# Products of du and B made with tokens on the partitions for seven steps of the last two state loops

## The edit

In block 6 the steps with p = 4 and 6 of the second half, and in block 7 those with p = 3, 5 of the first and 3, 5, 7 of the second, get their product in another way. TensorE transposes du (and once for each block the rows of B), ScalarE copies them out, multiplies each 128x128 part of du by one column of B, and TensorE transposes the products back into PSUM, where VectorE's scan reads them. The slots of q, k and the softmax in the arena hold the copies. The routing that ran in banks SB6 and TB7 moves to HB and FB5, and `turn_back` of the last block waits for it. Ahead of the expert loop the marks and token numbers are bf16 (two parts for a token), the experts' numbers are computed before the marks, the weights of tiles 2 and 3 wait for the first normalized rows, and one mask operation is dropped.

```diff
+TURNED = {6: ((), (4, 6)), 7: ((3, 5), (3, 5, 7))}
+FIRST_WEIGHTS = 2
...
             def drive(g):
+                if g in TURNED_STEPS:
+                    return
...
-                dve.wait_ge(sems["dbu"], g + 1)
+                if g in TURNED_STEPS:
+                    first_bank = SB6
+                    dve.wait_ge(sems["dbu_turn"], TURNED_STEPS.index(g) + 1)
+                else:
+                    first_bank = DB
+                    dve.wait_ge(sems["dbu"], dbu_upto(g + 1))
...
+            def turned_products(b, t):                      # ScalarE
+                h = t // STEPS
+                if (b, h) not in TURNED_HALVES:
+                    return
+                k = TURNED_HALVES.index((b, h))
+                if t == STEPS * h + 1:
+                    act.wait_ge(sems["du_turn"], k + 1)
+                    if (b, h - 1) not in TURNED_HALVES:
+                        act.activation(b_rows, bank[:, TB7, :].rearrange("p (j n) -> p j n", j=QB), ACT.Copy)
+                    act.activation(du_rows, bank[:, SB6, :].rearrange("p (j n) -> p j n", j=QB), ACT.Copy) \
+                        .then_inc(sems["du_rows"], 1)
+                    act.wait_ge(sems["du_rows"], k + 1)
+                for p in TURNED[b][h]:
+                    for state in range(2):
+                        if t == STEPS * h + 2 * p - 4 + state:
...
+                            for j in range(QB):
+                                last = act.activation(dbu_by_row[m % 2][:, state, j], du_rows[:, j], ACT.Copy,
+                                                      scale=b_rows[:, j, n:n + 1])
+                            last.then_inc(sems["dbu_rows"], 1)
...
             def beside(b, t):                               # ScalarE
...
+                    turned_products(b, t)
                     weights(b, t)
                     tail(b, 0, t)
...
+            def turned_products(b, t):                      # TensorE
...
+                if t == STEPS * h:
...
+                    pe.wait_ge(sems["du"], 2 * b + h)
...
+                    for j in range(QB):
+                        last = pe.transpose(bank[:, SB6, P * j:P * j + P], du[:, h, P * j:P * j + P], ident[:])
+                    last.then_inc(sems["du_turn"], 1)
+                for p in TURNED[b][h]:
+                    if t == STEPS * h + 2 * p - 2:
...
+                        for state in range(2):
+                            pe.wait_ge(sems["dbu_rows"], 2 * m + state + 1)
+                            for j in range(QB):
+                                last = pe.transpose(bank[:, SB6 + state, P * j:P * j + P], dbu_by_row[m % 2][:, state, j], ident[:])
+                        last.then_inc(sems["dbu_turn"], 1)
...
-                mm(bank[:, SB6, :], center[:], x3[:, k]).then_inc(sems["r_cen"], 1)
+                mm(bank[:, HB, :], center[:], x3[:, k]).then_inc(sems["r_cen"], 1)
...
+                if c == BLOCKS - 1:
+                    pe.wait_ge(sems["xrow"], SEQS - 1)
...
+            dve.tensor_reduce(expert_f, past, AX.X, ALU.add).then_inc(sems["experts"], 1)
             routed(dve.tensor_tensor(place, place, onehot, ALU.mult))
+            dve.wait_ge(sems["experts"], 1)
+            dve.tensor_scalar(expert_of[:], expert_f, float(E - 1), None, ALU.min).then_inc(sems["experts"], 1)
...
-            routed(dve.scalar_tensor_tensor(reached, tile_id[:].unsqueeze(1).to_broadcast([P, G, NT + 1]), float(-P),
-                                            row_f.unsqueeze(2).to_broadcast([P, G, NT + 1]), ALU.mult, ALU.add))
-            routed(dve.tensor_scalar(reached, reached, 0.0, None, ALU.is_ge))
+            routed(dve.tensor_tensor(reached, row_f.unsqueeze(2).to_broadcast([P, G, NT + 1]),
+                                     tile_rows[:].unsqueeze(1).to_broadcast([P, G, NT + 1]), ALU.is_ge))
...
             dve.wait_ge(sems["mark_mm"], 1)
+            routed(dve.tensor_copy(listed, bank[:, 0, 0:NT]))
+            routed(dve.scalar_tensor_tensor(listed, bank[:, 0, NT:2 * NT], float(P), listed, ALU.mult, ALU.add))
...
-                last = mm(bank[:, 0, 0:NT], mark[:, g], in_tile[:, g], g == 0, g == G - 1)
+                last = mm(bank[:, 0, 0:2 * NT], mark16[:, g], parts16[:, g].rearrange("p a n -> p (a n)"), g == 0, g == G - 1)
...
+                if FIRST_WEIGHTS <= i < AHEAD_WEIGHTS:
+                    sp.wait_ge(sems["nrow"], i - FIRST_WEIGHTS + 1)
```

More of the change, by code:

```diff
@@ L106, in build @@
     LAST = BLOCKS * STEPS
+    TURNED_STEPS = [STEPS * b + PAIRS * h + p for b in TURNED for h in range(HALVES) for p in TURNED[b][h]]
+    TURNED_HALVES = [(b, h) for b in TURNED for h in range(HALVES) if TURNED[b][h]]
     assert D == P and T == 512 and HALVES == 2
@@ L122, in build @@
         eminus = sb("eminus", [P, E])
-        token1 = sb("token1", [P, G])
+        token1 = sb("token1", [P, G, 2])
         earlier = sb("earlier", [P, P])
@@ L127, in build @@
         tile_id = sb("tile_id", [P, NT + 1])
+        tile_rows = sb("tile_rows", [P, NT + 1])
         eps_ln = sb("eps_ln", [P, 1])
@@ L204, in build @@
         nst = sq1
+        du_rows, b_rows, dbu_by_row = qs.rearrange("p (j n) -> p j n", j=QB), ks.rearrange("p (j n) -> p j n", j=QB), \
+            (prob.rearrange("p l (j n) -> p l j n", j=QB), probT.rearrange("p l (j n) -> p l j n", j=QB))
         bc_flat = bc[:].rearrange("p a b c t -> p (a b c t)")
@@ L254, in build @@
         slot_row = of_routing(P)
-        mark = arena[:, 0:G * P].rearrange("p (g n) -> p g n", n=P)
+        listed = of_routing(NT)
+        mark16 = arena[:, 0:G * P // 2].bitcast(BF16).rearrange("p (g n) -> p g n", n=P)
+        parts16 = of_routing(G * NT).bitcast(BF16).rearrange("p (g a n) -> p g a n", a=2, n=NT)
         expert_of = sb("expert_of", [P, NT], mybir.dt.int32)
@@ L268, in build @@
                 "tern", "scaled", "taps_in", "conv_w",
-                "dbu", "half", "scan", "dA", "hc", "yacc", "dub", "bc0", "bc1", "bc2", "bc4", "crow_out",
-                "raw", "park", "z", "zp", "zs", "xs", "xp", "prow", "dt", "spa", "spe", "spl", "delta", "du",
+                "dbu", "du_turn", "du_rows", "dbu_rows", "dbu_turn", "half", "scan", "dA", "hc", "yacc", "dub", "bc0", "bc1", "bc2", "bc4", "crow_out",
+                "raw", "park", "z", "zp", "zs", "xs", "xp", "prow", "dt", "softplus", "delta", "du",
                 "n_cen", "n_sq", "n_var", "n_log", "n_rs", "n_xl", "n_log2", "n_rs2", "n_xn",
-                "l_cen", "l_cp", "l_var", "l_log", "l_rs", "l_xn",
+                "l_cen", "l_cp", "l_var", "logged", "l_rs", "l_xn",
                 "ycp", "back", "gate", "out", "res",
-                "a_sq", "a_var", "a_log", "a_rs", "a_nrm", "a_q", "a_k", "a_qc", "a_kc", "a_v", "a_vc", "a_h", "a_s", "a_max",
+                "a_sq", "a_var", "a_rs", "a_nrm", "a_q", "a_k", "a_qc", "a_kc", "a_v", "a_vc", "a_h", "a_s", "a_max",
                 "a_exp", "a_t", "a_tc", "a_pv", "a_rec", "a_rb", "a_rbc", "a_norm", "a_o", "h1",
-                "f_sq", "f_var", "f_log", "f_rs", "f_nrm", "f_xh", "f_gate", "f_park", "f_gs", "f_up", "f_gu", "f_down", "x1",
+                "f_sq", "f_var", "f_rs", "f_nrm", "f_xh", "f_gate", "f_park", "f_gs", "f_up", "f_gu", "f_down", "x1",
                 "f_cen", "f_cp", "f_st", "f_slog", "f_rst", "f_fc", "f_fcp", "f_gelu", "f_neg", "f_hsq", "f_hlog", "f_hr", "f_scale",
@@ L285, in build, with dbu_upto @@
         STORED = ("even_stored", "odd_stored")
-        scores = bank[:, TB7, 0:G * (E + 1)].rearrange("p (g e) -> p g e", e=E + 1)
-        variances = bank[:, FB5, 2 * P:2 * P + G]
-        router_at = G * (E + 1)
+        scores = bank[:, FB5, 2 * P:2 * P + G * (E + 1)].rearrange("p (g e) -> p g e", e=E + 1)
+        router_at = 2 * P + G * (E + 1)
+        variances = bank[:, FB5, router_at + E:router_at + E + G]
         def rows_in(c, p):
             return 32 * BC_OF.count(BC_OF[p]) * (c + 1) - (32 if p == 0 else 0)
+        def dbu_upto(g):
+            return g - sum(1 for q in TURNED_STEPS if q < g)
         def mamba_of(c):
@@ L368, in spread_rows @@
                         freed = STEPS * (c - 1) + PAIRS + p + 1
-                        sp.wait_ge(sems["dbu"], freed)
+                        sp.wait_ge(sems["dbu"], dbu_upto(freed))
                         sp.wait_ge(sems["hc"], freed)
@@ L404, in _ @@
                 spread_rows(c)
-            sp.wait_ge(sems["dbu"], LAST - PAIRS + PAIRS // 4)
+            sp.wait_ge(sems["dbu"], dbu_upto(LAST - PAIRS + PAIRS // 4))
             sp.wait_ge(sems["hc"], LAST - PAIRS + PAIRS // 4)
@@ L413, in _ @@
             sp.dma_start(rows_out.rearrange("(g p) w -> p g w", p=P), trows).then_inc(sems["rows_stored"], 16)
-            sp.wait_ge(sems["dbu"], LAST)
+            sp.wait_ge(sems["dbu"], dbu_upto(LAST))
             sp.wait_ge(sems["hc"], LAST)
-            sp.wait_ge(sems["experts"], 1)
+            sp.wait_ge(sems["experts"], 2)
             for i in range(NT):
@@ L443, in head @@
```

(81 more changed lines are left out.)

8 lines of the change are left out of this document (3 added, 5 removed).

## What the kernel has to compute

```python
dA = jnp.exp(dt[..., None] * A)                       # 256 channels x 16 states
dBu = dt[..., None] * Bmat[:, :, None, :] * h[..., None]
state = Ai * state + dBui                             # for each token
y = jnp.einsum('bhd,bd->bh', state, Ci)
...
logits = x @ router_w + router_b
max_ind = jnp.argmax(route, axis=1)
for e in range(num_experts):
    h = x @ w1[e]; a, g = jnp.split(h, 2, axis=1)
    y = jax.nn.silu(a) * g @ w2[e]
    out = jnp.where((max_ind == e)[:, None], y, out)
```

## Baseline

| | |
|---|---|
| median time | 757.76 us |
| the profiled execution's own time | 762.09 us |
| its span | 760.2 us |
| PE busy | 608.4 us (80%) |
| VectorE (DVE) busy | 600.0 us (79%) |
| ScalarE (ACT) busy | 481.2 us (63%) |
| GpSimd (POOL) busy | 420.2 us (55%) |
| product du x B, 128x1024 (L997) | 68 of 1230 ns |
| scan, 128x1024 (L1021) | 68 of 2284 ns |
| product with C (L500) | 128 of 2358 ns |
| last block's state loop | about 591 to 653 us of the span |
| routing chain | 653 to 685 us |
| expert loop | 685 to 755 us |

### Its profile

The page is one execution under the profiler, slowest core; times in us unless marked ns, Lnnn a source line. Parts: engine busy times, 40 slices in busy tenths (PEclk is TensorE's granted clock), DMA queues, the critical chain, the costliest instruction groups (busy, mean ns, idle before and its releaser), DMA issues. The chain is left out here.

```text
span 760.2 us, 9774 instructions
## 1 busy us (share of the span) xinstructions
PE 608.4 (80%) x3320; PEld 407.0 (54%) x3320; DVE 600.0 (79%) x621; ACT 481.2 (63%) x872; POOL 420.2 (55%) x233
## 2 busy tenths in 40 slices
PE   7586687877988969986989977896786686769996
PEld 2143455545544555543645555444544475558995
DVE  3698999899898859878797877897997899553552
ACT  4669834766688788879777995777837543102231
POOL 0178764454566476544765446764866566315673
PEclk9689777798999989999899996999899877968999
DMA  4850830065006600009100380009201904055671
GB/s 129 299 183 15 310 136 1 0 253 208 28 0 215 246 0 1 1 26 378 57 1 1 128 332 1 0 1 331 115 0 52 394 2 114 1 172 169 233 236 49
DMA packets 35804, 91.63 MB, mean 121 GB/s; under 512 B 7635, under 2 KB 13258, under 8 KB 35754
## 3 DMA queue, kind: packets, MB, share of 16 engines
q1 hardware_dynamic: 34282, 87.93, 32.3%
q0 software_dynamic: 1472, 3.06, 1.4%
HBM read 87.87 MB, written 3.11 MB: 120 GB/s over the span
## 5 line engine op out<-in xcount | busy, mean ns | idle before, releaser
L500 POOL TENSOR_TENSOR hc<-hst,bc 128x1024 f32<-128x1024 f32 x128 | 301.1, 2358 | 246.9 <-DVE hst L1014 126.1
L638 ACT ACTIVATE dA<-delta,m_A_s 128x511 f32<-128x511 f32 x256 | 173.3, 712 | 18.8 <-DVE hst L1021 13.0
L1380 PE MATMUL bank<-ident,hc 128*128 128x128 f32 x1024 | 152.6, 300 | 25.7 <-POOL hc L500 25.5
L1380 PEld LDWEIGHTS bank<-ident,hc 128*128 128x128 f32 x1024 | 132.5, 157 | 61.2 <-POOL hc L500 37.9
L1021 DVE TENSOR_TENSOR_SCAN hst<-dA,bank 128x1024 f32<-128x1024 f32 x68 | 155.3, 2284 | 2.1 <-POOL hc L500 0.2
L997 DVE TENSOR_TENSOR bank<-bank,bc 128x1024 f32<-128x1024 f32 x68 | 83.6, 1230 | 11.8 <-ACT bank L627 8.6
L1014 DVE TENSOR_TENSOR_SCAN hst<-dA,bank 128x512 f32<-128x512 f32 x60 | 73.2, 1220 | 2.1
L1008 DVE TENSOR_TENSOR_SCAN hst<-dA,bank 128x512 f32<-128x512 f32 x60 | 72.9, 1215 | 1.0
L1285 PE MATMUL bank<-arena 128*32 128x128 f32 (+6 forms) x482 | 57.2, 361 | 14.3 <-ACT arena L728 7.9
L1285 PEld LDWEIGHTS bank<-arena 128*32 128x32 f32 (+2 forms) x482 | 31.6, 151 | 38.7 <-issue 17.9
L1285 PE MATMUL bank<-ht,bc 128*128 128x128 f32 x368 | 46.8, 282 | 0.7 <-ACT ht L899 0.7
(11 more groups left out here) (241 smaller groups left out, 1068.5 us busy)
## 6 DMA issues: line engine op xcount, KB each, us to landing
bc<-crows SPq DMA_DIRECT2D x126, 512.0 KB, 9.2
bc<-in_w SPq DMA_DIRECT2D x23, 512.0 KB, 4.4
xin<-in_xT SPq DMA_DIRECT2D x8, 256.0 KB, 4.2
rows_out<-arena SPq DMA_DIRECT2D x1, 1056.0 KB, 5.5
conv<-in_m_cw SPq DMA_DIRECT2D x2, 512.0 KB, 3.8
crows<-prow SPq DMA_DIRECT2D x8, 64.0 KB, 1.6
arena<-rows_out,source POOLq DMA_INDIRECT x23, 4.4
out_rows<-zs,target POOLq DMA_INDIRECT x23, 3.4
```

Source lines behind the costliest of these rows:

```text
L500: pool.tensor_tensor(hc[:, g % HCRING, states], hst[:, g % HRING, states], bc[:, p, 1, states], ALU.mult).then_inc(sems["hc"], 1)
L638: act.activation(dA[:, g % RING, j, 1:], delta[:, h, 1:], ACT.Exp, scale=M[mamba_of(c)]["A"][:, h, n:n + 1]).then_inc(sems["dA"], 1)
L1380: last = pe.matmul(bank[:, YB, P * j:P * j + P], hc[:, g % HCRING, n, P * j:P * j + P], ident[:], start=False, stop=s % PAIRS == PAIRS - 1 ...
```

## Measured

About level: a run takes 0.45% more time than it did.

The kernel with the change takes 763.29 us (median of 34 runs, 756.9 to 768.52), the kernel before on the same chips 759.74 us (34 runs). The ratio is 1.0045 with a 95% interval of 1.0027 to 1.0064: slower by 0.45%, about 3.5 us, a small loss but clear of the noise, where 5 us less were forecast. The profiled execution took 765.38 us with a span of 763.6 us, 3.4 us more than the span before.

What follows compares the result with a forecast made beforehand. Bounds: VectorE in steady steps, the ScalarE and TensorE chain to the next block's delta, then routing with marks. Terms +2 + 0 - 3.7 - 3.5 sum to about -5.2 us: 752.5 us, range 747.5 to 757.

Steps and rivals of the forecast that it cites:

- Steady steps: In VectorE's steady steps each turned step removes a 1.23 us product; seven are worth 8.6 us if nothing else binds.
- The second half of block 7: Block 7, second half: ScalarE has room and three products leave VectorE, -3.7 us.
- Block 6: Two turned steps give 2.5 us; idle 2.14 us absorbs half, the rest delays delta: loss of about 2 us.
- Block 7's first half: Two setup copies and four products ahead of ht's copy delay the gate about 2.3 us, eating 2.5 us: zero.
- Marks and routing: Ahead of the expert loop: bf16 cuts the 4.91 us mark wait to 0.5 us; with other terms, -3.5 us.
- The rival that was named: ScalarE's and TensorE's work in program order delays both delta chains and block's end: 8 against 7 us, 759; chance 0.05.

## Looking back

### Why the prediction was wrong

**Main cause.** The turned work (ScalarE's partial products and TensorE's transposes of them) was put into these engines' programs ahead of links of the chains that make the next block's delta and the last block's gate. The gate multiplies a block's output by silu(z), once ScalarE has copied that output out and TensorE has transposed it back (the turn-back). In block 6 that made the stretch from the last FFN's residual to the first scan of block 7 47.71 us instead of 40.13; without the two turned steps there it was 40.12 again and the kernel 7.8 us faster, and with the same 16 copies made a few slots earlier, in ScalarE's idle 4.7 us, it was 41.90 and the kernel 5.8 us faster. In early block 7 TensorE's transposes stood ahead of the turn-back of block 6; behind it, the kernel was 5.7 us faster. Together the losses of the two stretches, 7.6 and 4.2 us, are more than the 2.6 and 3.6 us that the second half of block 7 and the routing gave in the same profile.

**Steady steps, right.** The prediction had VectorE bound by product and scan, and each turned step worth its 1.23 us product where nothing else binds. The second half of block 7 shows it: the forecast was -3.7 us, and in five kernels with these three steps and another part of the change taken away or moved that stretch was 3.5 to 4.2 us shorter than before. In the profile of the full change it was only 2.6 us shorter.

**Block 6, the step that failed.** The prediction had seen that VectorE's gain would go into the wait for delta, and that ScalarE's copies lie in delta's chain. It put the loss at about 2 us, on the sentence that the idle 2.14 us ahead of the second xs copy absorbs half of them. They do not: the copies stand behind xs in ScalarE's program, and the same idle 2.14 us were still there. And the sum had no term for TensorE. Followed along the chain, counted from the residual, the second xs copy was not late (17.6 us in both), the first z copy 3.3 us late, the second 5.6, the B and C rows 6.6, softplus 7.6. Of these 7.6 us, 3.3 are TensorE's, whose z product stood behind eight transposes and the 1.9 us in which they waited for ScalarE; 2.3 are the two groups of partial products between the z copies; 1.0 is the x projection, which took 3.73 us against 2.75; and 1.0 came between the B and C rows and softplus, where eight more transposes stood ahead of the product that makes delta. ScalarE's four groups took 1.26 to 1.27 us each, 5.1 us in all, where "about 4" were counted. The 1.0 us of the x projection may not be the change's: a kernel with no turned step showed the same 3.73 us.

**Block 7's first half, failed too.** Forecast was a gate 2.3 us later, from two setup copies and four partial products of ScalarE ahead of its copy of ht, against 2.5 us gained: zero. The stretch took 36.92 us instead of 32.76, +4.2. The four products stand behind the copy of ht in the trace, so that copy was only 0.95 us late. What cost the time had no term: TensorE's eight transposes of the first turned step stood ahead of the turn-back and waited for ScalarE's eighth partial product, and the output product behind the gate then took 3.78 us instead of 1.98. The wait for the gate was 5.96 us instead of 0.77; with the transposes behind the turn-back it was 1.70, the output product took 1.98 us again, and the stretch took 31.13 us, a gain of 1.6.

**Marks and routing, right.** Forecast -3.5 us, measured -3.6 in the trace and -3.9 us in the kernel with no turned step. VectorE's wait for the mark products went from 4.91 to 0.43 us. One link grew, from the last residual to the copy of the means: 3.65 to 4.04 us, as this copy now waits for ScalarE's logarithm.

**The rival that was named** ("program order holds back both delta chains", 8 us against 7 gained, 759 us) described what happened and was given 0.05, though the second chain held back was the gate's and not delta's. The block's end, which it named too, was not held back: the last half of block 7 gained. Its loss was priced too low: the two stretches lost 11.8 us, and the others gained 6.2 us in the same profile. A part of that price could have been had from the rows: block 6's 16 copies, at the 0.28 us of the nearest row, are 4.5 us, and standing behind the idle 2.14 us they can use none of them. For the price of one copy the Trainium skill, on the page "ScalarE: Activation LUTs" (What ACT_TABLE_LOAD costs), has about 280 ns plus 0.833 ns a column for an ACTIVATE with one pointer operand, less about 93 ns where they follow each other: 0.29 us for 128 columns as an estimate. The trace agrees: 16 in 4.79 us, 0.30 each. For the order, TensorE held back the z product in the trace, behind transposes that waited 0.79 and 1.12 us for ScalarE. The Trainium skill, on the page "PSUM — Partial Sum Buffer" (Engine vs sequencer instructions), says that ScalarE's queue is strict FIFO and that matmuls start and complete in program order; the trace of the kernel after agrees, down to the 6.23 us in which TensorE stood at the x projection, though the products for the next transposes were ready at 578.3 us, 4.1 us before it began.

**What stays open.** The times of the full change spread more than those of the other kernels: of 36 executions (the 34 above and two more, one of them profiled) the 18 with a mean granted clock of 0.898 or more have a median of 760.2 us, the 18 with 0.894 or less 765.6 us. The kernel before ran with 0.890 to 0.897 at 757.0 to 762.3 us, so a mean clock of that height does not settle it by itself. No execution with the lower clock was profiled, and the profiled one (0.899) took 765.38 us, longer than any other of its group (at most 763.8). Whole-run gains of 5.7 to 7.8 us were taken against the median of both groups; against the faster one they would be about 3 us smaller, so it is the stretches, each of which returned where its cause was removed, that carry the explanation. In the profile of the full change the end of block 7 was 0.9 to 1.5 us longer than in the other kernels with three turned steps there: TensorE ran the router's variances near 648 us at a granted clock of 0.50 (1.71 us against 0.95), GpSimd then waited 3.76 us and the last C product came late. Whether this is what the slower executions have in common was not tried.

### What to carry to other kernels

Before work is moved to an engine that "has room", look at where in that engine's program it would stand, and at what stands behind it: idle time can be used only by instructions that stand ahead of the one that waits. Count each moved piece on the chain that ends the stage, on both engines that handle it, and put it behind the links of that chain or into a gap ahead of them. The longest wait in the profile need not be the one that costs: a scan waited 9.34 us for its transposes, but behind it VectorE waited another 1.27 us for delta. With the partial products made early the scan still waited 6.10 us, and the kernel was 5.8 us faster.

### What the runs showed of the hardware

A group of four 128x128 copies of ScalarE with a column as scale took 1.26 to 1.27 us, 16 of them 4.79 us: 0.30 us each, more than the 0.28 us that a single 128x128 copy out of PSUM without such a column shows.

The same four matmuls of the x projection ran at different granted clocks after about the same idle time. Busy time of the engines in that stretch, with the granted clock in the column PEclk (times in brackets are instructions), for the kernel after:

```profile
core 0: us, PE busy (x) PEld busy (x) DVE busy (x) ACT busy (x) POOL busy (x), PEclk, DMA share, GB/s
582.40:586.20 3.80, 3.75 (x6) 1.42 (x7) 0.00 (x0) 2.23 (x2) 0.00 (x0) 0.50 0.02 4
```

TensorE's timeline in the kernel before:

```profile
579.38 2.75 PE L1285 MATMUL bank<-xs,m_wx_s 128*96 128x512 f32 x4 [3.78 <-ACT xs L593]
```

and in the kernel with no turned step:

```profile
578.73 3.73 PE L1339 MATMUL bank<-xs,m_wx_s 128*96 128x512 f32 x4 [3.79 <-ACT xs L614]
```

The granted clock was 0.50, 1.2 GHz, in the kernel after and in the one with no turned step, after 6.23 and 3.79 us of idle time. In the kernel before it was 0.68 on average over these products, a mix of the two levels, after 3.78 us. With no turned step the way from the residual to the first scan of block 7 took 40.98 us against 40.13 before, so a loss of that size came without any turned step. The output product of block 6, four matmuls of 512 columns, took 3.78 us at a granted clock of 0.50 in the full change and 1.98 us at 1.00 (2.4 GHz) with the transposes behind the turn-back.
